# The order of the first loads in a DLRM tower: indices and dense rows of tile 0 ahead of the tables

**Profile.** One profiled execution on the slowest core, in us unless ns is written; L12 is line 12 of the kernel. 1 busy time (PEld: TensorE's weight loads), 2 busy tenths in 40 slices (PEclk: granted clock), 3 DMA queues, 4 the chain that ended last, 5 costly groups with the idle time before them and its releaser, 6 DMA issues.

```text
span 451.8 us, 8765 instructions
## 1 busy us (share of the span) xinstructions
PE 377.4 (84%) x2782; PEld 349.9 (77%) x2782; DVE 223.7 (50%) x522; ACT 257.7 (57%) x528; POOL 316.2 (70%) x332
## 2 busy tenths in 40 slices
PE   0537889789998879997898799996998799667997
PEld 0537788678897879887887799896988799566976
DVE  5547685627335644565345725564345734244510
ACT  2235776628557665767457656766456655534542
POOL 4787777777777777777777777777777777774020
PEclk9997999959999999999899989999899989885899
DMA  3573232531225222431225222431234121521040
GB/s 121 158 190 108 74 102 61 173 82 48 60 54 186 70 52 63 162 90 49 59 68 177 61 53 52 167 87 46 59 119 129 52 58 52 177 71 41 9 135 2
DMA packets 32579, 40.42 MB, mean 89 GB/s; under 512 B 21377, under 2 KB 23958, under 8 KB 32532
## 3 DMA queue, kind: packets, MB, share of 16 engines
q0 software_dynamic: 10144, 20.59, 17.4%
q1 hardware_dynamic: 22414, 19.57, 13.6%
HBM read 30.15 MB, written 9.97 MB: 89 GB/s over the span
## 4 chain that ended last, share of the span: by engine, by line
POOL 68%; issue 22%; PE 7%; DMA 2%; ACT 1%; POOLq 0%; SPq 0%
POOL rows L504 68%; PE ps_gram L628 2%; PE ps_mlp L566 2%; PE ps_mlp L571 2%; DMA idx<-in_ids 1%; DMA rows<-in_tbl,idx 1%; PE ps_mlp L576 0%; PE ps_turn L566 0%; ACT h L712 0%; ACT h L707 0%; PE ps_turn L596 0%; POOLq L500 0%; SPq L453 0%; POOLq L496 0%; POOLq L502 0%
## 5 line engine op out<-in xcount | busy, mean ns | idle before, releaser
L504 POOL DMA_INDIRECT rows<-in_tbl,idx x312 | 309.9, 993 | 99.7 <-issue 99.7
L541 PE MATMUL ps_hot<-onehot,tab_hi 125*128 125x256 f32 x416 | 129.8, 333 | 34.0 <-DVE onehot L796 21.9
L628 PE MATMUL ps_gram<-turned 128*128 128x104 f32 x1024 | 142.2, 287 | 8.1 <-ACT turned L661 6.9
L695 ACT ACTIVATE gram<-ps_gram 32x104 f32<-32x104 f32 x256 | 88.1, 344 | 101.7 <-PE ps_gram L628 97.1
L628 PEld LDWEIGHTS ps_gram<-turned 128*128 128x128 f32 x1024 | 135.7, 205 | 13.0 <-issue 8.1
L796 DVE TENSOR_SCALAR onehot<-ids_all,row_no 125x512 fp32r<-125x512 f16 (+1 forms) x224 | 103.9, 482 | 76.8 <-PE ps_hot L541 71.0
L806 DVE COPY gram<-ps_gram 32x104 f32<-32x104 f32 x256 | 87.4, 342 | 96.4 <-PE ps_gram L628 91.2
L541 PEld LDWEIGHTS ps_hot<-onehot,tab_hi 125*128 125x128 f32 x416 | 83.2, 200 | 38.0 <-DVE tab_lo L862 20.1
L541 PE MATMUL ps_hot<-onehot,tab_lo 125*128 125x256 f32 x416 | 112.4, 291 | 0.0
L661 ACT ACTIVATE turned<-ps_turn 128x256 f32<-128x256 f32 (+2 forms) x105 | 84.9, 854 | 28.7 <-PE ps_turn L596 27.7
L541 PEld LDWEIGHTS ps_hot<-onehot,tab_lo 125*128 125x128 f32 x416 | 83.3, 200 | 0.0
(11 more groups left out here) (53 smaller groups left out, 162.7 us busy)
## 6 DMA issues: line engine op xcount, KB each, us to landing
gram_scratch<-gram SPq DMA_DIRECT2D x8, 832.0 KB
rows<-in_tbl,idx POOLq DMA_INDIRECT x312, 2.5
gram<-in_tbl SPq DMA_DIRECT2D x7, 500.0 KB
gram_scratch<-gram SPq DMA_DIRECT2D x8, 384.0 KB
pairs<-gram_scratch SPq DMA_DIRECT2D x92, 26.0 KB
dense_in<-in_r_dense_output SPq DMA_DIRECT2D x16, 64.0 KB
h<-in_W_top SPq DMA_DIRECT2D x2, 256.0 KB, 10.2
w<-in_W_top SPq DMA_DIRECT2D x1, 512.0 KB, 4.1
```

The lines of the kernel that those rows point to most:

```text
L504: pool.indirect_dma_start(rows[:, tt % 2, n, :], None, tables[t], bass.IndirectOffsetOnAxis(ap=idx[:, tt, t:t + 1], axis=0)).then_inc(gath ...
L541: last = nc.tensor.matmul(ps_hot[:, n, :], tab[0:VP, u * PAIRED + n, step, :], onehot[0:VP, s % OH_BUFS, n, :], start=(step == 0 and part ...
L628: last = nc.tensor.matmul(ps_gram[kb % 2][:, i * 4 * FM:(i + 1) * 4 * FM], four.rearrange("d b f -> d (b f)"), four[:, :, 1:F], start=True ...
L695: last = nc.scalar.activation(gram_dst(par, tl, kb, j), gram_src(kb, j), ACT.Copy)
```

**Starting point.**

| what | before |
|---|---|
| time, median of 3 executions | 454.23 us (452.43, 454.23, 454.47) |
| span of the profiled execution, first to last instruction | 451.8 us |
| TensorE (PE) busy | 377.4 us, 84% |
| GpSimd (POOL) busy | 316.2 us, 70% |
| ScalarE (ACT) busy | 257.7 us, 57% |
| VectorE (DVE) busy | 223.7 us, 50% |
| mean granted TensorE clock | 0.940 |
| DMA, mean over the span | 89 GB/s |

**Task.**

```python
def reference(r_dense_output, ids, tbl_0, ..., tbl_25, W_top1, b_top1, W_top2, b_top2, W_top3):
    e = jnp.stack([tbl_0[ids[:, 0]], ..., tbl_25[ids[:, 25]]], axis=1)     # 2048 x 26 x 128
    combined = jnp.concatenate([r_dense_output[:, None, :], e], axis=1)    # 2048 x 27 x 128
    interactions = jnp.einsum('bfd,bgd->bfg', combined, combined)
    iu, ju = jnp.triu_indices(27, k=1)
    z = jnp.concatenate([r_dense_output, interactions[:, iu, ju]], axis=1)
    h = jnp.concatenate([z, r_dense_output], axis=1)                       # 2048 x 607
    h = jnp.maximum(h @ W_top1 + b_top1, 0.0)                              # 512
    h = jnp.maximum(h @ W_top2 + b_top2, 0.0)                              # 256
    return h @ W_top3                                                      # 1
```

**Change tried.** SyncE issues the same loads in another order. The indices and dense rows of tile 0 come first, then the transposed ids, then the indices of tile 1, and the tables behind them; dense rows of tile 1 come after the second table, and the indices of tiles 2 and 3 after the third and fourth, as before.

```diff
+            load_idx(0, 0)
+            load_dense(0, 0)
             sp.dma_start(ids_in, ids_t).then_inc(ids_up, 16)
+            load_idx(P, 1)
             for n, t in enumerate(hot):
                 if n >= STAGES:
 
                     sp.wait_ge(lo_ready, n - STAGES + 1)
                 sp.dma_start(stage[n % STAGES], tables[t].rearrange("(p c) d -> p (c d)", c=CK)).then_inc(
                     stage_up[n % STAGES], 16)
-                if n < 4:
+                if 2 <= n < 4:
                     load_idx(n * P, n)
-                if n < TILES:
-                    load_dense(n * P, n)
+                if n == 1:
+                    load_dense(P, 1)
             load_weights()
```

**After the run.** Run time went down by 1.2%.

| what | before | after |
|---|---|---|
| time, median of 4 executions on the same chip | 453.69 us (452.43 to 454.47) | 448.39 us (447.69 to 449.82) |
| span of the profiled execution | 451.8 us | 446.5 us (its own time: 448.37 us) |
| TensorE busy | 377.4 us | 376.8 us |
| GpSimd busy | 316.2 us | 315.0 us |
| mean granted TensorE clock | 0.940 | 0.943 |

The ratio is 0.9883, 95% interval 0.9858 to 0.9909: 5.3 us faster. Later, 19 executions of before had a median of 453.55 us; without the longest, which fell in the chip's slow state, they ran from 449.29 to 455.27 us, so two medians of this kernel can differ by a few tenths without a cause.

The account below looks back on a forecast made before the run. The prediction took GpSimd's unbroken gathers to set the time. From 454.23 us it took 3.9 for the earlier first gather and added 0.3 for slower gathers: about 450.6 us, range 449.0 to 452.8.

Parts of the forecast that it names:

- The path: Loading the first indices earlier starts GpSimd's gathers earlier, and the shift reaches the end if TensorE can follow.
- the start of the first gather: GpSimd's first gather, after its constants: predicted at about 5.1 us instead of 9.04, 3.9 us earlier.
- GpSimd sets the time: GpSimd's 312 gathers run back to back, 0.30 us apart, from 9.04 us, and never wait for TensorE.
- the length of the gathers: Some three more gathers run beside the table loads and are slower: 0.3 us taken off the gain.
- TensorE's later start: TensorE beginning tile 0 after the lookups: later table loads cost a little of its slack, nothing at the end.
- The road to a slower kernel: Slowed table loads end the lookups 2 us later, TensorE is too full: 455.5 us; chance of slower 0.03.
- the tail: After the last rows land, at 412.75 to 415.29 us: a fixed tail, with no term in the sum.

**Why the direction was right and the size too small.**

**The main cause.** The kernel became 5.3 us faster (453.69 to 448.39 us) because GpSimd's unbroken row of 312 gathers starts 4.78 us earlier, at 4.26 instead of 9.04 us. The indices that the first gather needs no longer queue behind the 208 KB of transposed ids and a 500 KB table (no run tells the two apart). With only this load moved to the front the kernel took 447.85 us, ratio 0.986; with all the other moves and this load still behind the first table it took 453.56 us, ratio 1.0014.

**What failed.** The forecast of 450.6 us lies 2.2 us above the measured 448.39, and 448.39 lies below the range. The path was right; two terms of the sum were not: the start of the first gather was put at 5.1 us and was 4.26, worth 0.9 us, and the gathers were made 0.3 us longer and were 1.2 us shorter in the profiled execution, worth 1.5 us. The sum also began from 454.23 us, the median of three executions; with the fourth it is 453.69, another 0.5 us. A slower tail took 0.7 us back. The start is the term that the runs confirm; that of the gathers is less sure, as told below.

**Right: GpSimd sets the time, and its start is carried to the end.** The argument was that the gathers of before run with 0.30 us between them and never wait for TensorE. After the change the steps are still 0.30 us, and the last wait for rows moved from 412.75 to 406.78 us. The chain's share for GpSimd fell from 68% to 53% only because it crosses to TensorE at 93.01 us, at a wait of GpSimd's queue that held no gather back: the next one started after the usual 0.30 us. A share is not a proof of a new limit; the idle time before the instruction is.

**Mis-sized: the start of the first gather.** The forecast took 1.07 us from the landing of the indices to the first gather and put the same 1.07 us behind GpSimd's last constant: 5.1 us, a gain of 3.9. The real step behind the constant is 0.19 us, and the gain 4.78. Of the 1.07 us, 0.92 us were an "issue" piece that the chain of before shows ahead of the first gather only when GpSimd had been waiting for the indices; with the indices behind the first table in the new order it was 0.92 us again. The first gather of the second tile, for which they lay ready, stood behind the plain 0.30 us. What GpSimd does in those 0.9 us no row says; in after, its constants may have hidden it.

**Wrong in sign: the length of the gathers.** The forecast took 0.3 us off the gain for gathers made slower by the table loads beside them. They became 1.2 us shorter in all (309.9 to 308.7 us). What lengthens them is mostly not the loads: in before, the 157 gathers that began while VectorE did nothing took 0.94 us each on average, and in after the seven gathers from 7.62 to 15.12 us took 0.94 or 0.95 us each while the tables loaded. A gather that begins while VectorE does a two-input subtraction lasts about as long as the rest of it longer: the first gather of before began at 9.04 us, 0.09 us into a subtraction of 1.23 us, and took 2.18 us; the first of after met none and took 1.17. With the subtractions left out and the loads as they were, before fell from 453.55 to 449.39 us (ratio 0.9917, interval 0.9889 to 0.9946), and the full change from 448.39 to 445.65. So the subtractions cost 4.2 us before and 2.7 us after. That some of the gain comes from when gathers and subtractions meet is likely but not shown: the difference of 1.4 us is within the spread, and with the indices of tile 0 moved alone the kernel was as fast (447.85 us) though its gathers took 310.1 us, while with only the other moves they took 308.2 us and the kernel gained nothing. The Trainium skill, "SBUF — State Buffer", section "SBUF: two separate sides", names a mechanism that no run here isolates: VectorE in a 2-port mode, or with two SBUF inputs against a GpSimd operation that reads SBUF, and GpSimd take one pair of ports in turn, and the one that comes second is blocked until the first is done. For a gather behind a subtraction the trace agrees (1.97 us with 1.07 us of a subtraction left, against 0.94 us alone); for a subtraction behind a gather it does not: one that began at 13.11 us inside a gather took 1.22 us, no longer than those that began outside any gather (1.23 us at 8.95 and 22.50 us).

**Right in outcome, too small in size: TensorE's later start.** The forecast was that the lookups would cost TensorE a little of its slack. TensorE began on tile 0 at 46.10 instead of 41.50 us, 4.6 us later. Two things go with it: the last hot table is ready for ScalarE at 41.30 instead of 38.45 us, and from 38 to 46 us TensorE was granted 0.57 of its clock in place of 0.90. In both kernels the clock stood at 0.50, the lower of its two levels (1.2 instead of 2.4 GHz), for a few us around the end of a stretch in which TensorE was idle; in after this lies about 6 us later, on the last lookups ahead of tile 0. Before, then after (stretch, its length, busy us of TensorE matmul and load, VectorE, ScalarE and GpSimd, granted clock, DMA share, GB/s):

```profile
30.00:34.00 4.00, 0.00 (x0) 0.00 (x0) 0.12 (x1) 1.20 (x2) 3.09 (x4) 0.84 0.64 165
34.00:38.00 4.00, 2.35 (x11) 2.38 (x12) 3.44 (x7) 1.28 (x3) 3.09 (x4) 0.50 0.45 147
```

```profile
34.00:38.00 4.00, 0.00 (x0) 0.00 (x0) 0.45 (x1) 1.53 (x3) 3.09 (x4) 1.00 0.53 155
40.00:44.00 4.00, 4.00 (x21) 3.84 (x21) 2.75 (x6) 1.49 (x2) 3.11 (x3) 0.50 0.50 141
```

With only the indices moved it began at 44.16 us, with only the rest of the order at 42.12. None of it reached the end: TensorE had slack to give, and its waits for gathered rows shrank from 15.2 to 7.1 us. The kernels that began at 44.16 and 46.10 us are as fast as each other within the spread. The road to a slower kernel that the forecast named, lookups 2 us late and TensorE too full to catch up, began as described, at more than twice that size, and did not cost time.

**Not forecast: the tail.** The last products of pairs took 10.48 instead of 9.78 us under a granted clock of 0.73 instead of 0.78, which gave 0.7 us back. This is one execution of each; no run here isolates it.

The sum again, in profiled spans: -4.78 (forecast -3.9), -1.2 (forecast +0.3), +0.7 (forecast 0) = -5.3 us, where -3.6 was forecast.

**What to carry to other kernels.**

Find the engine that runs without a pause and ask what its first instruction waits for: here a 13 KB load behind 708 KB of others landed 6.41 us after its issue, and the 4.78 us by which the first gather could start earlier went into the time. Price the new start from an instruction of that engine that found its input ready, not from one that had waited. When the engine is GpSimd, look at what VectorE does at the moment each gather begins before blaming the DMA queues for a long one.

**What the runs showed of the hardware.**

- A gather of 128 rows that begins inside a VectorE subtraction of 125x1024 fp32 values from SBUF is longer by about the rest of that subtraction. In the other order neither is lengthened (0.94 and 1.22 us), and when both began at 25.64 us of after the gather took 0.94 and the subtraction 1.26 us.
- Of the 311 gathers of before behind the first, the 157 that began while VectorE was idle took 0.94 us on average, as did the 64 that began while it copied products out of PSUM (at most 0.13 us more). The 65 that began inside a one-hot comparison (125x512, fp16 to fp32r) took 0.11 us more on average, 7.1 us together.
- The order in which they begin does not spare every gather: with the indices of tile 0 moved alone, the first one (4.26 us) took 1.82 instead of 1.17 us when the conversion of the ids (26x2048, int32 to fp16) began at 4.74 us inside it; in after, where the conversion began at 5.13 us, late in the first gather, that took 1.17. This is one case of each.
- GpSimd's queue passes a tile's waits ahead of the tile's gathers: in after, the wait passed at 93.01 us belongs to a tile whose first gather starts at 107.97 us, with 11 gathers started in between; in before, that passed at 21.22 us belongs to one whose first gather starts at 39.05 us, with 12 in between.
- A gather that began at 7.62 us inside a VectorE memset, which has no input, stayed at 0.94 us. Timeline of after:

```profile
6.81 1.12 DVE L858 MEMSET turned<- 128x1280 f32 x1 [0.33 <-DVE ids_f L853]
...
7.62 0.94 POOL L507 DMA_INDIRECT rows<-in_tbl,idx  x1 [0.30 <-issue]
```

- GpSimd's first gather behind a wait for its indices stood 0.92 us in "issue", against 0.19 us of idle time where the indices had landed and constants came just ahead. The cause was not isolated.
- TensorE's granted clock between 38 and 46 us was 0.90 before and 0.57 after, behind a stretch (30 to 38 us) in which it was busy 2.35 and 3.29 us of 8. It stood at 0.50 from 34 to 38 us in before and from 40 to 44 us in after; in both TensorE had been idle for 4 us shortly before (30 to 34 and 34 to 38 us). No run here isolates why it fell.
